# Narrow cross-attentions unfolded, wide values folded in the kernelized attention, and a different last unit of the talking heads

## The diff under test

In the three narrow cross-attentions values stay in head form: they are spread on TensorE by a constant 0/1 matrix and masked by VectorE into a table `Vb` with a column of ones for each head, so that the product with the probabilities gives outputs and denominators together. VectorE divides the 64 outputs of a unit, two units' outputs are turned, and a projection with `wo` follows. GpSimd's division of the probabilities, VectorE's sum over them and the folding go. The wide cross-attention keeps its folding, which is now done at the end of the kernelized attention, in place of products that were thrown away. A constant of 680 columns (348 KB) is loaded at the start.

In the talking heads, a group of width below 120 is searched from below on negated scores, in as many rounds as the (width - 63)-th smallest needs, after one reduction for the highest score. The last two groups are chosen and weighted on VectorE, half of the last output copies goes to VectorE, the last projection is split in two, and the discarded products `keep_warm` go.

```diff
+                    for c in range(NCH):
+                        ins = pe.matmul(ps_o[:, c // 4, c % 4 * P:(c % 4 + 1) * P], core.spread[0:SC, c * P:(c + 1) * P],
+                                        V[:].rearrange("p h d -> p (h d)"), start=True, stop=True)
...
+                                ins = pe.matmul(ps_o[:, u % 2, 0:HU * dv], PTs[:, u % 3, c, :],
+                                                Vb[:, half, c].rearrange("p h d -> p (h d)"), start=(c == 0), stop=(c == NCH - 1))
...
+                            both = O[:, u % 4 - 1:u % 4 + 1, :].rearrange("p u n -> p (u n)")
+                            ins = pe.transpose(turned_o, both, ident)
...
+                            chain.done(dve.reciprocal(rden[:, u, :], outputs(u)[:, :, dh]))
+                        chain.wait()
...
+                        dve.tensor_tensor(O[:, u % 4, :].rearrange("p (h d) -> p h d", h=HU),
+                                          outputs(u)[:, :, 0:dh],
+                                          rden[:, u, :].unsqueeze(2).to_broadcast([P, HU, dh]), ALU.mult).then_inc(o_ready, 1)
...
-                ahead.tensor(pe, next_bank, ps_t[:, 0:P], (1, 4, 4, 4, 2))
+                def fold_beside(n):
+                    if n < 3:
+                        context.fold_values(pe, n, context_w)
+                ahead.tensor(pe, next_bank, ps_t[:, 0:P], (1, 0, 0, 2, 2), fold_beside)
...
-    WARM_TAIL = (0, 0, 4, 4, 4, 4, 0, 0, 0, 0, 0)
-    WARM_N = 256
...
+    CLOSING = NGROUP - 2
...
+    def from_below(g):
+        return rank_below(g) < (ROUNDS - 1) * 8
+    def rank_below(g):
+        return width(g) - TOP
...
+    def rounds(half, g=None):
+        if g is not None and from_below(g):
+            return rank_below(g) // 8 + 1
         return ROUNDS // (1 + half)
...
-                    for part in (bias, clear, choose, weights):
+                    for part in (bias, clear, choose, weights) if g < CLOSING else (bias, clear):
                         part(g)
                         part(g + 1)
...
+                        if q == NUNIT - 1 and j % 4 == 0:
+                            pe.wait_ge(oT_ready, 4 * q + j // 4 + 1)
+                            pe.wait_ge(last_oT, j // 4 + 1)
...
-                    if n >= NGROUP:
-                        keep_warm(WARM_TAIL[n - NGROUP])
...
+                def highest(g):
...
+                    dve.tensor_reduce(kth[:, g % 4:g % 4 + 1], Dt[:, g % NDT, 0:width(g)], AX, ALU.min).then_inc(step[g % 2], 1)
...
+                for part in (choose, weights):
+                    part(CLOSING)
+                    part(CLOSING + 1)
                 residual(NUNIT - 2)
+                for half in range(2):
+                    keep_last_outputs(half)
                 residual(NUNIT - 1)
```

More of the change, by code:

```diff
@@ L86 @@
 STRIP, STRIPS = (0, 256, 486, 718), 896
+NSPREAD = -(-HALF * SC // P)
+SPREAD, NALLSPREAD = columns(("rows", NSPREAD * P), ("heads", NSPREAD * HALF))
 class Core:
@@ L273, in __init__ @@
         self.st, self.core, self.index = st, core, index
-        self.wide = index == WIDE
-        self.pieces = ATT64 if self.wide else ATT8
-        self.nj = NH * (64 if self.wide else 8) // P
+        self.pieces = ATT64
+        self.nj = NH * 64 // P
         self.w = core.arena[index % 2]
@@ L282, in __init__ @@
         at += 2 * NCHUNK * P
[L283 to L285 removed]
+        self.VM = self.w[:, at:at + 2 * STRIPS].rearrange("p (a n) -> p a n", a=2)
+        assert at + 2 * STRIPS <= ARENA
         self.k_made, self.k_masked = st.sem("ctx_k_made"), st.sem("ctx_k_masked")
@@ L318, in masks @@
     def masks(self, half):
-        return self.core.const("head64" if self.wide else "head8")[:, half * HALF:(half + 1) * HALF]
+        return self.core.const("head64")[:, half * HALF:(half + 1) * HALF]
     def mask_keys(self, dve, half, bank, KM):
         heads = slice(half * HALF, (half + 1) * HALF)
[L324 to L335, removed]
@@ L337, in mask_values @@
-    def mask_values(self, dve, half, bank):
[L339 to L351, removed]
+        dve.wait_ge(self.k_made, half + 1)
@@ new lines, in mask_keys @@
+        made = bank(half)[:, 0:4 * SC].rearrange("p (j s) -> p j s", j=4)
+        dve.tensor_tensor(KM[:, heads, :].rearrange("p (j a) s -> p j a s", a=2), made.unsqueeze(2).to_broadcast([P, 4, 2, SC]),
+                          self.masks(half).rearrange("p (j a) -> p j a", a=2).unsqueeze(3).to_broadcast([P, 4, 2, SC]),
+                          ALU.mult).then_inc(self.k_masked, 1)
+    def mask_values(self, dve, half, bank):
+        dve.wait_ge(self.v_made, half + 1)
+        dve.wait_ge(self.v_cleared, 1)
+        for j in range(4):
+            ins = dve.tensor_tensor(self.VM[:, half, STRIP[j]:STRIP[j] + 2 * SC].rearrange("p (a s) -> p a s", a=2),
+                                    bank(half)[:, j * SC:(j + 1) * SC].unsqueeze(1).to_broadcast([P, 2, SC]),
+                                    self.masks(half)[:, 2 * j:2 * j + 2].unsqueeze(2).to_broadcast([P, 2, SC]), ALU.mult)
+        ins.then_inc(self.v_masked, 1)
@@ L353, in clear @@
     def clear(self, pool):
-        pool.memset(self.VM if self.wide else self.VM[:, :, HALF * SC:], 0.0).then_inc(self.v_cleared, 1)
+        pool.memset(self.VM, 0.0).then_inc(self.v_cleared, 1)
     def fold_keys(self, pe, i, bank, KM):
@@ L373, in fold_values @@
     def fold_values(self, pe, i, bank):
-        if i == 0 and not self.wide:
+        if i == 0:
             pe.wait_ge(self.v_masked, 2)
-            pe.wait_ge(self.v_cleared, 1)
         c, _ = self.pieces["wo"]
@@ L381, in fold_values @@
             out = bank(i)[:, x % 4 * P:(x % 4 + 1) * P]
[L382 to L388, removed]
+            pairs = [j for j in range(4) if 2 * SC * j < P * (part + 1) and 2 * SC * (j + 1) > P * part]
+            for j in pairs:
+                at, y = STRIP[j] + P * part - 2 * SC * j, c + (4 * half + j) * P
+                ins = pe.matmul(out, self.VM[:, half, at:at + P], self.w[:, y:y + P], start=(j == pairs[0]), stop=(j == pairs[-1]))
         ins.then_inc(self.v_folded, 1)
@@ L980, in cross_attention @@
     nc = core.nc
+    NJ = NH * dh // P
     scale = float(dh) ** -0.5
     wide = dh == 64
-    G, HU = 4, HALF
+    G, HU = 4, NH // 2
     nt = x.shape[1]
     NU = 2 * nt
+    NB = 2
+    LAG_TURN, LAG_WEIGH, LAG_TURN_O, LAG_OUT = 2, 3, 4, 5
+    K_BANK = 4
+    n_v = min(BANK, NJ * P)
+    NV = NJ * P // n_v
+    head_mask = "head64" if wide else "head8"
+    dv = dh if wide else dh + 1
+    CW = SC if wide else P
+    NCH = -(-HU * SC // CW)
+    PARTS = (range(0, (NCH + 1) // 2), range((NCH + 1) // 2, NCH))
@@ new lines, in turns_o @@
+    def turns_o(u):
+        return wide or u % 2 == 1
+    program = []
+    for r in range(NU + LAG_OUT):
+        for kind, u in (("out", r - LAG_OUT), ("scores", r), ("turn", r - LAG_TURN), ("turn_o", r - LAG_TURN_O), ("weigh", r - LAG_WEIGH)):
+            if 0 <= u < NU and (kind != "out" or u % 2 == 1) and (kind != "turn_o" or turns_o(u)):
+                program.append((kind, u))
+    in_t = ("turn",) + (("out", "turn_o") if wide else ())
+    uses = [(kind, u, g) for kind, u in program if kind in in_t for g in range(2 if kind == "turn" else 1)]
@@ L986, in cross_attention, with wide_cross_attention @@
+def wide_cross_attention(core, index):
+    nc = core.nc
+    scale = 64.0 ** -0.5
+    G, HU = 4, HALF
+    x = core.X
+    NU = 2 * NT
     LAG_TURN, LAG_WEIGH, LAG_ADD = 2, 3, 5
@@ L989, in cross_attention @@
     with ExitStack() as ctx:
-        st = Step(core, ctx, index, pieces)
+        st = Step(core, ctx, index, ATT64)
         ahead = Ahead(st)
-        context = Context(st, index)
+        context = Folded(st, index)
         xnT = core.xnT
-        QT = None if wide else st.sb("QT", [P, nt * P])
         sc = st.sb("sc", [P, 2, HU, SC])
@@ L1003, in cross_attention @@
         dve_done = st.sem("dve_done")
-        padded, q_made, q_kept = (st.sem(n) for n in ("padded", "q_made", "q_kept"))
+        padded = st.sem("padded")
         scored, topped, shifted, exped, summed, normed, last_normed = (st.sem(n) for n in (
@@ L1100, in weigh @@
                     if half:
[L1101 to L1107, removed]
+                        pe.matmul(out, core.ones[:, :], core.row("x1_bo"), start=False, stop=True).then_inc(out_made, 1)
                 for r in range(NU + LAG_WEIGH):
@@ L1117, in _ @@
                         turn(r - LAG_TURN)
-                ahead.tensor(pe, next_bank, ps_o[:, 0, 0:P], (0, 0, 3, 1, 1) if nt == NT else (4, 1, 1))
+                ahead.tensor(pe, next_bank, ps_o[:, 0, 0:P], (0, 0, 3, 1, 1))
             @block.scalar
@@ L1122, in _ @@
                 st.arrive(act)
[L1123 to L1127, removed]
+                act.activation(gate[:], st.piece("gate"), ACT.Tanh)
                 def exponentials(u):
@@ L1187, in residual @@
                     dve.wait_ge(out_made, t + 1)
[L1188 to L1191, removed]
```

(63 more changed lines are left out.)

384 lines of the change are left out of this document (334 added, 50 removed).

## The program it belongs to

```python
# narrow cross-attention, 16 heads of 8 (layers 0, 2 and 3; biases differ)
Q, K, V = split(x @ Wq.T + bq), split(ctx @ Wk.T + bk), split(ctx @ Wv.T + bv)
attn = softmax(einsum('bhqd,bhkd->bhqk', Q, K) / scale)
x = einsum('bhqk,bhkd->bhqd', attn, V).reshape(B, -1, 128) @ Wo.T + bo
# wide cross-attention, 16 heads of 64 (layer 1)
out = einsum('bhqk,bkhd->bqhd', softmax(scores), v).reshape(B, SQ, 1024) @ w_out + b_out
return out * tanh(gate[0])
# talking heads (layer 2), 16 heads of 64, 64 memory keys ahead of the causal ones
dots = einsum('bhij,hk->bkij', einsum('bhid,bhjd->bhij', q, k) * SCALE, pre_proj)
dots = where(causal, mask_value, dots)
kth = top_k(dots, 64)[0][..., -1:]
dots = where(dots < kth, mask_value, dots)
attn = einsum('bhij,hk->bkij', softmax(dots), post_proj)
out = einsum('bhij,bhjd->bhid', attn, v).reshape(b, n, 1024) @ Wout.T + bout
```

## The kernel as it stood

| | before |
|---|---|
| time, three runs (us) | 1064.12, 1032.28, 1054.26 |
| the profiled execution's own time (us) | 1034.86 |
| its span on the slowest core (us) | 1033.0 |
| TensorE busy, of that core | 852.4 us (83%) |
| VectorE busy | 696.1 us (67%) |
| ScalarE busy | 412.7 us (40%) |
| GpSimd busy | 333.9 us (32%) |

### One profiled run, no edit

How to read it: one execution, slowest core, us unless ns; L and a number is a source line. 1 busy time by engine, 2 the same in 40 slices (tenths; PEclk the granted TensorE clock), 3 DMA queues, 4 the chain that set the end, 5 groups by cost and what they waited for, 6 DMA issues and landing times. The chain is left out here.

```text
span 1033.0 us, 15661 instructions; the slowest of 8 cores (1019.5 to 1033.0 us)
## 1 busy us (share of the span) xinstructions
PE 852.4 (83%) x4954; PEld 678.5 (66%) x4954; DVE 696.1 (67%) x2491; ACT 412.7 (40%) x1008; POOL 333.9 (32%) x525
## 2 busy tenths in 40 slices
PE   6897898897999877686784867777898899889878
PEld 3565677686798665464673656676775679666667
DVE  5647555657312499999999999999936521454345
ACT  4553343323443554443424333342423344453333
POOL 1002231223212054554546544665732211200023
PEclk9899899989699999898896988896778779989789
DMA  4003000221300000000000000000004020000300
GB/s 105 1 2 123 1 23 1 83 101 63 117 1 12 0 2 1 1 1 1 1 2 1 1 1 1 1 1 1 2 1 167 1 92 1 11 1 1 124 15 7
DMA packets 2675, 27.59 MB, mean 27 GB/s; under 512 B 545, under 2 KB 801, under 8 KB 1570
## 3 DMA queue, kind: packets, MB, share of 16 engines
q1 hardware_dynamic: 2594, 26.59, 7.4%
HBM read 26.46 MB, written 0.13 MB: 26 GB/s over the span
## 5 line engine op out<-in xcount | busy, mean ns | idle before, releaser
L2467 DVE MAX8 top<-arena_even 128x8 f32<-128x192 f32 (+30 forms) x473 | 162.9, 384 | 0.0
L2472 DVE MATCH_REPLACE8 arena_even<-top,arena_even 128x264 f32<-128x264 f32 (+46 forms) x409 | 153.0, 380 | 0.0
L221 POOL TENSOR_TENSOR ln_rstd<-ln_var,consts 128x1 f32<-128x1 f32 x44 | 24.9, 566 | 279.8 <-DVE ln_var L191 277.7
L2360 ACT ACTIVATE arena_odd<-Dk,nb 128x264 f32<-128x264 f32 (+31 forms) x64 | 36.1, 564 | 145.5 <-POOL Dk L2155 145.2
L2240 PE MATMUL ps_c<-post_over,arena_odd 128*128 128x128 f32 (+1 forms) x384 | 71.3, 321 | 16.3 <-ACT AT L2380 9.2
L2219 PE MATMUL ps_m<-arena_even 128*128 128x264 f32 (+55 forms) x112 | 47.4, 510 | 40.3 <-ACT arena_even L2334 40.3
L1523 DVE SCALAR_TENSOR_TENSOR X<-ps_y,cw,X 128x128 f32<-128x128 f32 x90 | 25.7, 344 | 81.4 <-PE ps_y L1353 81.4
L2240 PEld LDWEIGHTS ps_c<-post_over,arena_odd 128*128 128x128 f32 (+1 forms) x384 | 55.0, 208 | 26.3 <-issue 12.9
L2153 POOL TENSOR_SCALAR Dk<-Dt,kth 128x520 f32<-128x520 f32 (+24 forms) x25 | 49.3, 1974 | 70.6 <-DVE kth L2483 70.6
L2068 PE MATMUL ps_c<-QB,KT 128*128 128x128 f32 (+1 forms) x336 | 51.5, 317 | 23.0 <-ACT AT L2380 22.1
L2068 PEld LDWEIGHTS ps_c<-QB,KT 128*128 128x128 f32 (+1 forms) x336 | 47.5, 220 | 23.6 <-issue 23.6
(11 more groups left out here) (459 smaller groups left out, 2206.0 us busy)
## 6 DMA issues: line engine op xcount, KB each, us to landing
arena_even<-w_dram SPq DMA_DIRECT2D x1, 4180.0 KB, 13.7
arena_odd<-w_dram SPq DMA_DIRECT2D x1, 4100.0 KB, 14.2
arena_odd<-w_dram SPq DMA_DIRECT2D x1, 3460.0 KB, 10.6
arena_even<-w_dram SPq DMA_DIRECT2D x1, 3076.0 KB, 10.7
arena_even<-w_dram SPq DMA_DIRECT2D x1, 2944.0 KB, 10.3
arena_odd<-w_dram SPq DMA_DIRECT2D x1, 2306.0 KB, 9.2
arena_even<-w_dram SPq DMA_DIRECT2D x1, 2057.5 KB, 8.0
arena_even<-w_dram SPq DMA_DIRECT2D x1, 1024.0 KB, 10.6
```

The source lines that it names most:

```text
L2360: act.activation(A[:, g % 4, 0:w], Dk[:, g % 3, 0:w], ACT.Exp, bias=nb[:, g % 4:g % 4 + 1], scale=scale, accum_out=den[:, g % 4:g % 4 + 1] ...
L2467: dve.max(eight(g, r, half), source(g, r, half)).then_inc(step[g % 2], 1)
L2472: dve.match_replace(source(g, 1, half), eight(g, r, half), source(g, r, half), -BIG).then_inc(step[g % 2], 1)
```

## Expected

Stages run one after another, so savings add; VectorE's searches pace the talking heads' last unit. Talking heads 11 us, narrow stages 10, wide folding 1, less 1 for the first load: 21 off 1033, giving 1012 us, range 998 to 1033.

## Measured

The kernel now needs 1.3% less time.

The changed kernel is faster, by less than forecast: 1030.56 us against 1044.36 us before (medians of 22 runs each). The ratio of the times is 0.987, 95% interval 0.984 to 0.991; on the profiled execution's 1033 us that is 13 us. Executions in which the cores of one die were granted a lower clock than the others, or which took over 1.5% longer than the fastest, are left out of the ratios, which is why ratios and medians differ.

The account below looks back on a forecast made before the run.

Parts of the forecast that it names:

- The end of the talking heads: End of the talking heads' last unit: dropping three bursts of discarded products, 1.9 to 2.0 us each, saves 5.8 us.
- the choice on VectorE: Talking heads' end: choosing on VectorE saves more, but mostly behind the projection of the unit before; no size given.
- a lower clock: Talking heads' tail: without the bursts TensorE may fall to its lower clock; 2 us charged.
- a way to save only 8 us: Narrow chain as slow as GpSimd's pass was, unwarmed tail halving TensorE's clock into next stage: 1025 us; no separate chance.
- The rival read from the same place: Talking heads' end, stated with a follow-up: bursts only stand in the way, whole 4 to 6 us slower; no chance given.
- The search of the last unit: Talking heads: VectorE saves 7.7 us minus six short reductions, but GpSimd's 4.5 us a pair becomes the limit; 4 us counted.
- The narrow stages: Three narrow cross-attentions: 4 us saved in each of two, 2 us in the shorter third; sum 10 us.
- The 0.4 us a unit and 2 us of folding: Narrow cross-attentions: some 0.4 us gained in each of 8 units, plus 2 us of folding.
- The 1 us for a longer end: Narrow cross-attentions: a longer tail takes 1 us off the gain.
- The wide stage: Wide cross-attention: its folding moves into products that were thrown away, saving 1 us.
- The 1 us for the larger first load: Start of the kernel: the larger first load costs 1 us.

## Afterwards

### Why the prediction was right in direction and too large in size

The kernel got faster by 1.3% (13 us of 1033) where 2.0% (21 us, to 1012 us) was forecast. The main cause of what was gained is the narrow cross-attentions, whose three stages lost 10.7 us (45.5 to 41.2, 43.5 to 41.8, and 57.3 to 52.6 us with the feed-forward behind the last), with 3.7 us from the shorter search of the talking heads' last unit and 2.7 us from the wide cross-attention. The main cause of what was missed is TensorE's clock at the end of the talking heads, which cost 6.5 us where 2 were charged.

- **The end of the talking heads: the step that failed.** The forecast took 5.8 us of discarded products off the stretch behind the last search, expected the choice on VectorE to help a little more, and charged only 2 us for a lower clock. The stretch went from 20.1 to 18.8 us. The granted clock there fell from 0.94 to 0.72 (mean of the cores), and where it was lowest TensorE's eight records for the previous unit's outputs took 2.80 us instead of 1.64, its projection 3.67 instead of 1.96; ScalarE's exponential of the last groups stood behind a copy that waited for them. That this is the cause was shown: with two discarded products after each of eleven groups ahead of the end, and one at four steps behind, the clock was 1.00 on all cores, the stretch took 12.3 us, and the stage 435.7 us instead of 445. It agrees that with the new talking heads alone in the old kernel, nothing added, one core had the full clock there and took 11.6 us, the others 16.9 to 19.8. So the lower clock costs 6.5 us (18.8 less 12.3), and the charge for it was too small by 4.5 us. The prediction had named this clock as one half of a way to save only 8 us; its other half, narrow stages no faster than before, did not come.
- **The same stretch, a term without a price.** The talking heads were put at 11 us, but the terms with numbers, 4 for the search and 5.8 for the bursts less 2 for the clock, give 7.8; the other 3.2 us stand for the choice on VectorE and were read from no row. Compared at the full clock, one core each, the stretch took 19.1 us in the kernel before (granted 0.99), 17.0 with the new code and the bursts, and 11.6 without them: an estimate of 2.1 us for the new code and 5.4 for the bursts, close to the 5.8.
- **The rival read from the same place** was that the discarded products only stood in the way. With the four bursts put back where they were, the stretch took 21.6 us, 2.8 us more than without, and the whole 0.988 of the kernel before, against 0.987. Bursts behind the last search lose in the stretch and change nothing measurable in the whole; products ahead of it shorten the stretch and the stage.
- **The search of the last unit: right in number, not in mechanism.** Forecast were 4 us, because GpSimd's 4.5 us for each pair of groups would become the limit behind VectorE's saving of 7.7 us less six short reductions. It went from 24.7 to 21.0 us, 3.7 less. VectorE's work fell by 5.8 to 6.0 us, as that saving has it, and then filled 18.9 of the 20.1 us that six cores took, with 0.7 us of waiting for GpSimd; these cores gained 4.6. Two cores gained only 1.1, as VectorE waited 4.4 us for a projection that TensorE, granted 0.50 in the 3.9 us ahead of the search on both, reached late; with the products added ahead of the end, at 1.00 on all cores, no core took more than 20.6 us. The mean near 4 is partly luck.
- **The narrow stages: the sum right, its parts not.** Forecast 10 us (4, 4 and 2), measured 10.7 (4.3, 1.7 and 4.7). The 0.4 us a unit and 2 us of folding, 5.2 us for 8 units, agree with the way from the first to the last unit's shift, 5.8 us shorter in layer 0 and 4.7 in layer 2. The 1 us for a longer end is where they part: in layer 0 the start grew by 1.9 us and the end shrank by 0.4, in layer 2 the end grew by 2.8 us, and it took 19.7 us on a core at 0.59 of the clock and 15.2 at 0.89. That the errors cancel in the sum is luck.
- **The wide stage: undersized.** Forecast 1 us, measured 2.7. Without the folding it takes 22.8 instead of 25.6 us from its first to its last unit's shift. The kernelized attention, where the folding now stands, took 1.0 us more in this profile, but 44.5 to 44.8 us in three others of the same code, against 44.5 before; in the two left, where the third level of the clock told of below appears, it took 46.6 and 48.1. The 1 us for the larger first load was 1.6.
- **Left out: the clock elsewhere.** The prediction let unchanged stages stand. In the first profile they took some 4 us more, among them the feed-forwards of layers 0 and 2 with 1.5 and 1.3 us. The same code of a feed-forward took 49.3 us at 0.93 and 46.3 us at 1.00. Over five profiles of the new narrow stages and two of the old these feed-forwards differ by 0.8 and 0.9 us, less than the five differ among each other (47.1 to 49.6 us in layer 0). Products added in the narrow stages raised the clock and cost as much as they brought (0.990 of the kernel before). How much of the whole's missing 8 us lies here rather than in the talking heads stays open to a few us.

The Trainium skill, page "TensorE: Matmul & The Clock Gate", section "What's actually happening", says that the default state of TensorE is throttled and that activity releases the throttle. The trace agrees: the end of the talking heads was granted 0.62 to 0.82 as it was and 1.00 with more work on TensorE. The Trainium skill, same page, section "Architectural detail: the array is 16× 32×32, not 1× 128×128", lists ScalarE's queue as strictly first in, first out; the exponential at 760.5 us, whose scores were ready at 758.0 us, agrees.

### What to carry to other kernels

Ask before discarded products are taken out, or work beside TensorE is made shorter, what clock the next dependent products will get: price them at the lower clock in one case and at the full clock in the other, and give both. Where a stage ends with a dependent chain of products, the clock has to be up before the chain begins; filling the waits of the last stretch ahead of it made 18.8 us into 12.3 us here, while bursts inside the chain cost 2.8 us. Compare stages over several executions before a few us of one profile are put down to a change, as the same code differed by up to 3 us with the clock alone.

### What was not expected of the hardware

The busy share of TensorE did not tell its clock: in the kernel before TensorE shows as busy 22.86 us of 24.70 us of the last search and was granted 0.66; with the products added it shows as busy 19.90 of 19.90 us and was granted 1.00. A third level of the clock appears in some executions. Two windows of core 0 from 140 to 220 us, the first of the kernel with products ahead of the talking heads' end, the second of the changed kernel, with the same code there:

```profile
140.00:220.00 80.00, 74.48 (x397) 61.45 (x395) 42.28 (x118) 24.29 (x47) 14.63 (x22) 0.81 0.08 27
```

```profile
140.00:220.00 80.00, 71.90 (x439) 58.94 (x438) 49.17 (x159) 26.56 (x52) 18.86 (x30) 0.98 0.08 27
```

The clock records hold 0.81 for nearly all of the first window, neither 0.5 nor 1, and 397 instead of 439 matrix products were done in it. As a mean over the cores such stretches summed to none in the profile before, 35 us in the first profile of the changed kernel, 100 us in its second and 104 us in that with products ahead of the talking heads' end. The Trainium skill, page "TensorE: Matmul & The Clock Gate", section "Seeing it yourself", tells of a limiter at 13/16 of the clock, 0.81, once three cores of a die run dense products; the 0.81 agrees. It also says that the limiter takes the whole die, and there the traces differ: in the first profile of the changed kernel cores 4 and 5 had 139 us of it each and cores 6 and 7, of the same die, none. What set it off in these executions no run here shows.
